# Inverse roots of the late tile groups in two steps per place, and their rows finished four tiles behind the group

### What does this kernel compute?

```python
h = (x - mu) / jnp.sqrt(var + LN_EPS) * ln_gamma + ln_beta
shared_out = silu(einsum('btd,fd->btf', h, sw1)) @ sw2.T
probs = softmax(h @ router_w.T);  top_prob, top_idx = max, argmax of probs
routed_out = the same two products with ternary weights of expert top_idx, times top_prob
x = layernorm(x + shared_out + routed_out)      # over the 128 columns; x is (32, 256, 128), f32
```

### Which lines change?

Before, `row_root` does one step in each of the four gaps of a place for the groups before the last two, and two steps for the group of tiles 64 to 67; after, every group from tile 48 on takes two. (The last group, tiles 68 to 70, is done in one piece behind the loop in both.) The earliest place in which a tile of these groups is finished moves from the group's end + 6 to the group's end + 4, with the limit of two tiles per place kept.

```diff
                 for n in range(NR - 1):
-                    rate = 1 if n < NR - 2 else 2
+                    rate = 1 if ROOTS[n] < LATE else 2
                     for step in range(rate * (4 * (j - ROOTS[n + 1]) + m - 3), rate * (4 * (j - ROOTS[n + 1]) + m - 2)):
                         if 0 <= step <= RT_STEPS:
                             row_root(n, step)
...
+LATE = 48
...
-        F_AT.append(max(ROOTS[n + 1] + 6, F_AT[t - 1] + 1 if 0 < t < 48 else F_AT[t - 2] + 1 if t else 0))
+        F_AT.append(max(ROOTS[n + 1] + (6 if ROOTS[n] < LATE else 4),
+                        F_AT[t - 1] + 1 if 0 < t < LATE else F_AT[t - 2] + 1 if t else 0))
```

### Where does the old version spend its time?

The page is one execution under the profiler, slowest core; times in us unless marked ns, Lnnn a source line. Parts: engine busy times, 40 slices in busy tenths (PEclk is TensorE's granted clock), DMA queues, the critical chain, the costliest instruction groups (busy, mean ns, idle before and its releaser), DMA issues.

```text
span 399.4 us, 8348 instructions
## 1 busy us (share of the span) xinstructions
PE 355.6 (89%) x2684; PEld 265.3 (66%) x2684; DVE 302.6 (76%) x1050; ACT 236.2 (59%) x465; POOL 196.2 (49%) x216
## 2 busy tenths in 40 slices
PE   9999999999999899998785839899999999999900
PEld 3444444344444577785655739899999999999900
DVE  7989986577777898988677564977877877888840
ACT  5998484555554679796554453335665566567520
POOL 2432333421100022337887887677777745447771
PEclk9999999999999999999998997999999999999955
DMA  5226690395500021111221421233233222211110
GB/s 158 78 28 137 130 145 10 113 267 200 213 2 2 29 80 53 54 55 53 92 57 40 108 62 55 67 95 91 76 102 87 82 71 79 68 55 48 53 49 17
DMA packets 46970, 32.58 MB, mean 82 GB/s; under 512 B 26720, under 2 KB 39776, under 8 KB 46928
## 3 DMA queue, kind: packets, MB, share of 16 engines
q1 hardware_dynamic: 41168, 18.01, 19.6%
q0 software_dynamic: 5184, 13.78, 9.7%
q10 hardware_dynamic: 576, 0.27, 0.3%
HBM read 16.16 MB, written 13.77 MB: 75 GB/s over the span
## 4 chain that ended last, share of the span: by engine, by line
PE 73%; POOL 11%; DVE 9%; issue 4%; ACT 1%; POOLq 0%; DVEq 0%; ACTq 0%
PE bank L392 12%; PE bank L557 8%; PE bank L568 7%; PE bank L571 7%; PE bank L554 7%; POOL sorted_rows L1376 7%; PE bank L415 5%; PE bank L433 5%; PE bank L398 4%; PE bank L476 4%; PE bank L444 4%; PE bank L496 3%; POOL kk L1355 2%; PE bank L494 2%; PE bank L527 2%
## 5 line engine op out<-in xcount | busy, mean ns | idle before, releaser
L1393 POOL DMA_INDIRECT out<-u_reg,e_reg x71 | 69.3, 976 | 36.3 <-ACT u_reg L767 23.5
L759 ACT ACTIVATE u_reg<-bank 128x512 f32<-128x512 f32 x71 | 42.5, 598 | 61.3 <-PE bank L557 60.8
L1376 POOL DMA_INDIRECT sorted_rows<-t_reg,slot x64 | 66.2, 1035 | 20.3 <-issue 17.8
L392 PE MATMUL bank<-work,late 128*128 128x512 f32 (+3 forms) x112 | 50.2, 590 | 0.0
L1355 POOL TENSOR_TENSOR kk<-var_a,half_neg 128x4 f32<-128x4 f32 x16 | 16.5, 1031 | 64.0 <-DVE var_a L1146 63.8
L1320 POOL TENSOR_TENSOR work<-work 128x512 f32<-128x512 f32 x18 | 23.0, 1276 | 49.1 <-DVE work L847 49.0
L557 PE MATMUL bank<-u_reg 128*128 128x128 f32 x284 | 44.9, 281 | 1.8 <-DVE u_reg L1180 1.8
L554 PE MATMUL bank<-u_reg 128*128 128x128 f32 x284 | 44.1, 279 | 2.0 <-ACT t_reg L705 2.0
L568 PE MATMUL bank<-u_reg 128*128 128x128 f32 x284 | 43.8, 277 | 0.0
L571 PE MATMUL bank<-u_reg 128*128 128x128 f32 x284 | 43.8, 277 | 0.0
L1209 DVE SCALAR_TENSOR_TENSOR u_reg<-e_reg,bank 128x128 f32<-128x128 f32 x71 | 24.6, 347 | 25.0 <-PE bank L571 23.6
(11 more groups left out here) (211 smaller groups left out, 727.0 us busy)
## 6 DMA issues: line engine op xcount, KB each, us to landing
work<-xT SPq DMA_DIRECT2D x32, 256.0 KB, 2.8
sorted_rows<-o_reg POOLq DMA_DIRECT2D x6, 786.0 KB, 4.0
e_reg<-sorted_rows SPq DMA_DIRECT2D x71, 65.5 KB
out<-u_reg,e_reg POOLq DMA_INDIRECT x71, 2.2
t_reg<-t_reg SPq DMA_DIRECT2D x8, 128.0 KB, 3.2
work<-ew SPq DMA_DIRECT2D x8, 128.0 KB, 4.0
t_reg<-ew SPq DMA_DIRECT2D x1, 1024.0 KB, 11.1
sorted_rows<-t_reg,slot POOLq DMA_INDIRECT x64, 2.4
```

Of the source, the lines that this page charges most:

```text
L392: mm(tap_columns(at, tap), w_taps[:, tap * P:(tap + 1) * P], seen_columns(xT_sb[k % XR], tap), start=(tap == 3), stop=False)
L759: af(hs[j % 4], bank[2 + j % 3][:, :], ACT.Silu).then_inc(S["d_act"], 1)
L1376: g.indirect_dma_start(sorted_rows, bass.IndirectOffsetOnAxis(ap=slot[:, t:t + 1], axis=0), z_rows[:, t, :], None).then_inc(S[f"scat{b}"], 16)
L1393: g.indirect_dma_start(out, bass.IndirectOffsetOnAxis(ap=zs[j % ZN][:, DM:DM + 1].bitcast(I32), axis=0), yt[j % YR], None).then_inc(S[f"d_ ...
```

### How long did it take before?

| | |
|---|---|
| Median of 3 runs | 400.9 us (400.78 to 401.97) |
| Profiled execution | 401.37 us, span 399.4 us |
| TensorE busy | 355.6 us (89%) |
| VectorE busy | 302.6 us (76%) |
| ScalarE busy | 236.2 us (59%) |
| GpSimd busy | 196.2 us (49%) |
| Chain that ended last | PE 73%, POOL 11%, DVE 9%, issue 4% |
| 71 scatters (L1393) | 69.3 us busy, 976 ns each |
| 71 finishing activations (L767) | 33.0 us busy, 485 ns each |

### What was expected?

TensorE is full up to 377 us, but GpSimd's back-to-back scatters from tile 47 set the end. No gain from earlier finishing, +0.4 us from stalls ahead of that queue: 400.9 + 0.4, about 401.3 us, range 400.4 to 402.3.

### Faster or slower?

The kernel now needs 0.54% more time.

The changed kernel took 403.5 us (median of 8 runs, 402.85 to 404.66) against 401.51 us for the kernel before, run beside it (400.78 to 402.39). The ratio is 1.0054, 95% interval 1.0037 to 1.0071: about 2.2 us slower, between 1.5 and 2.9 us.

What follows compares the result with a forecast made beforehand.

Steps and rivals of the forecast that it cites:

- Moving tiles 56 to 63 forward gains nothing: GpSimd's scatters of tiles 47 to 70 run back to back until 391.4 us, so earlier finishing gains nothing.
- Four more steps ahead of the copy: VectorE, first full place after each changed group: four more root steps precede the routed-weights copy, 0.6 to 0.8 us.
- TensorE loses 0.2 us at three groups and 0.5 us at the last: TensorE, waiting for the copy: stalls of 0.2 us at three groups, 0.5 at the last; ends about 1.1 us later.
- Tile 64 is ready in time: GpSimd's queue: tile 64 ready at 382.9 against 383.2 us, nothing added; only the first two groups' stalls count, +0.4 us.
- The strongest way to the other side: TensorE loses 0.7 us at each of four groups, tile 64 ready at 384.6, GpSimd runs dry, about 402.9 us.
- the slower side: Whole kernel: slower by over 0.3%, chance 0.18.

### Why was the prediction wrong?

The prediction said 401.3 us (400.4 to 402.3), no measurable change. The changed kernel took 403.5 us against 401.51 us beside it, 0.54% slower (0.37 to 0.71%).

The main cause: the added root steps on VectorE run ahead of the copy of the routed weights that TensorE waits for, and TensorE lost 2.9 us by it, 0.56 to 0.81 us at each of the four changed groups of tiles. (A place is one turn of the loop over the tiles; its copy fetches the routed weights of the place four later. The root steps run in four gaps of each place, between VectorE's other work. The places in which ScalarE finishes the tiles are the other half of the change.) Two root steps per gap alone, without the new finishing places, made the kernel 0.72% slower (404.28 against 401.2 us), the new finishing places alone cost nothing that shows (401.43 against 401.2 us, ratio 1.0002), and with the copy put ahead of the steps, all else as changed, it came back to 401.58 us (1.0012). The same early copy in the kernel before moved nothing (0.9994).

Step by step:

- Forecast: Moving tiles 56 to 63 forward gains nothing, because GpSimd's scatters of tiles 47 to 70 run back to back. Right. They start 1.26 us apart, and the finishing places alone left the time where it was. Once TensorE was late, the earlier finishing moved the dry spot of GpSimd from tile 60 to tile 64; whether it saved time by that (2.9 us lost without it, 2.2 us with it) lies within the intervals. Such a queue shows in the profile as idle times of 0.30 us, all alike.
- Forecast: Four more steps ahead of the copy cost 0.6 to 0.8 us in the place that follows a group. A little too low: from the copy before it to this one it took 0.79, 1.00, 0.87 and 0.81 us longer at the four groups (at the first, 348.75 to 351.13 instead of 348.75 to 350.34).
- Forecast: TensorE loses 0.2 us at three groups and 0.5 us at the last, 1.1 us in all. This is the step that failed: it lost 0.56, 0.76, 0.77 and 0.81 us, 2.9 in all. I had read the slack of the copy at one place, 0.65 us, and took it for all; in the following place of the four groups it was 0.79, 0.79, 0.65 and 0.28 us. In the place in which a group is complete, the copy stands behind a register load and had ended only 0.09 us before its use at all four (at the first 349.18, used at 349.27). The one step added there I counted as 0.2 us into the next place's slack; it delayed that copy at once, by 0.41, 0.39, 0.27 and 0.21 us. With this step taken out of that place, and the other steps following one later, the loss of TensorE fell from 2.9 to 1.53 us and the kernel took 402.21 against 401.54 us. Of that, 0.89 us arose at the last group, nearly all of it at and behind the copy of the following place, which had only 0.28 us of slack: TensorE has no transposes there that would give VectorE time (1.85 us from use to use, 2.17 to 2.29 us at the other groups).
- Forecast: Tile 64 is ready in time, so only the stalls ahead of tile 47 count. It followed from the failed step. Its form was right: the end is set by the later of two routes, GpSimd's queue and the root of tiles 64 to 67 behind TensorE, and the second had 0.7 us in hand (ScalarE began on tile 64 at 381.36, a scatter can follow 0.77 us behind, it started at 382.83). With 2.9 us lost instead of 1.1 the second route is the later one: 2.9 - 0.7 = 2.2 us, which is what was measured. With 1.53 us lost it gives 0.8 us, and 0.6 us (0.1 to 1.0) was measured. With two root steps per gap but the old finishing places the queue ran dry earlier, at tile 60, where only 0.14 us was in hand: 2.9 - 0.14 = 2.8 us, and 2.9 us (2.0 to 3.8) was measured.
- Forecast: The strongest way to the other side: 0.7 us lost at each of the four groups, tile 64 ready at 384.6 us, GpSimd runs dry, about 402.9 us. That is what happened: GpSimd stood 1.25 us in front of tile 64, whose scatter started at 384.88. I had given the slower side 18%, though the copy with the least slack could be read in the trace of before.

The Trainium skill, "VectorE: DVE Perf Modes", section "Rules for kernel authors", advises for chained operations to minimise their count. The trace agrees that a step has a price of its own, whatever its width: one Newton step (L1246) took 156 ns on 8 columns and 151 ns on 4. So the roots of groups of 4 tiles take about twice the VectorE time per tile of those of groups of 8. The small slack behind the register load does not come from that: at place 48, behind a group of 8, the copy had also ended 0.09 us before its use (341.53, used at 341.62).

The rows for that, groups by line and form on VectorE of the kernel before, 300 to 380 us:

```profile
L1246 DVE TENSOR_TENSOR late<-late 128x4 f32<-128x4 f32 x14 | 2.1, 151 | 0.0
...
L1246 DVE TENSOR_TENSOR late<-late 128x8 f32<-128x8 f32 x10 | 1.6, 156 | 0.0
```

### What carries over to other kernels?

Before work is threaded into the gaps of a loop, read the slack of what another engine waits for, in every kind of iteration that gets more of that work and not in one alone; here it was the iterations with a register load, and the one without a block of transposes beside them, that broke. What another engine needs goes ahead of what nobody waits for soon. And when a serial queue sets the end, ask both when it starts and at which later item it would run dry: a delay elsewhere costs nothing up to the slack of that item and its full size beyond it.

### What did the hardware show that I had not expected?

A small VectorE step just ahead of a register load on the same engine cost 0.41, 0.39, 0.27 and 0.21 us at the four groups, though in three of the four cases it lasted only 0.17 or 0.18 us (0.37 us in the last). The load did not wait for the step's end: it began when the last step ahead of it began. At the first group that is 348.2 in both traces, and the last step ahead started at 348.17 before (lasting to 348.53) and at 348.16 after. From the start of that step to the start of the copy it was 0.58 or 0.59 us in seven of the eight cases, and 0.65 us where the load took 415 ns. So the added step costs the time by which it starts behind the step before it, on which it waits: 0.40, 0.39, 0.21 and 0.21 us. The first two are long because the step before lasted 0.36 us there instead of 0.17 us; why it did is open. The load at the first group, by its line, before and then after (columns: shortest, median, longest in ns):

```profile
L1175 DVEq TENSOR_LOAD <-weights_at x1: 342/342/342, 348.2 to 348.2; - x1
...
L1175 DVEq TENSOR_LOAD <-weights_at x1: 344/344/344, 348.2 to 348.2; - x1
```

The five loads from 340 us on in the trace after:

```profile
L1175 DVEq TENSOR_LOAD <-weights_at x5: 341/344/415, 340.1 to 372.9; - x5
```

The Trainium skill, "DMA: Bandwidth & Descriptors", section "Latency and other measured facts", gives about 600 ns as the floor of such a load. Here the measurement decides: 341 to 415 ns in these rows, and of the 18 loads in that trace only the first, at 230.6 us, came near 600 ns, with 594; the next longest took 470 ns.

A stall of TensorE can also stay without price: with the new finishing places alone its last product started 1.43 us later (379.85 instead of 378.42), since ScalarE had waited 3.34 us for a root ahead of a hidden activation, and the time stayed (401.43 against 401.2 us). The scatter of tile 64 had moved by only 0.3 us.
